# Reading the first sample's reciprocals from SBUF, and a new order of the copies around it

## The diff under test

In `normalise`, sample 0 waits for the landing of its piece and takes it from SBUF; samples 1 to 3 take the PSUM buffer as before. VectorE's `prepare` moves behind all four multiplies. ScalarE makes three copies per tile: the copy for sample 1 stands where that for sample 0 stood, and waits for the multiplies of the tile before alone. The last exponential (`exp1(n, 4)`) moves ahead of the first layer's exponential.

```diff
--- before.py
+++ after.py
@@ -388,9 +388,13 @@
             dve.tensor_scalar(field_d[:, :, :], field_d[:, :, :], sign, None, ALU.mult).then_inc(signed, 1)
 
             def normalise(m, b):
-                dve.wait_ge(spread1, GROUPS * m + b + 1)
+                if b == 0:
+                    dve.wait_ge(inv_in[0], 16 * (m + 1))
+                else:
+                    dve.wait_ge(spread1, (GROUPS - 1) * m + b)
                 part = e1[m % 2][:, b, :, :]
-                dve.tensor_tensor(part, part, inv_ps.unsqueeze(1).to_broadcast([P, NI, 2 * G1]),
+                inverse = inv_bc[:, 0, :] if b == 0 else inv_ps
+                dve.tensor_tensor(part, part, inverse.unsqueeze(1).to_broadcast([P, NI, 2 * G1]),
                                   ALU.mult).then_inc(norm1_ready, 1)
 
             def prepare(n):
@@ -453,12 +457,9 @@
                     for h in range(2):
                         dve.stream_shuffle(r1_dup[:, h, :], r1[:, :], [KH * h + k % KH for k in range(K)]).then_inc(r1_spread, 1)
                 if prev:
-                    normalise(n - 1, 0)
+                    for b in range(GROUPS):
+                        normalise(n - 1, b)
                 prepare(n)
-                if prev:
-                    normalise(n - 1, 1)
-                    normalise(n - 1, 2)
-                    normalise(n - 1, 3)
 
             for n in range(FIRST, LAST):
                 step(n)
@@ -492,10 +493,12 @@
                 act.activation(e1[n % 2][:, :, i, :], wide[:, :, 0:2 * G1], ACT.Exp).then_inc(exp1_ready, 1)
 
             def spread(m, b):
-                if b == 0:
+                act.wait_ge(inv_in[b], 16 * (m + 1))
+                if b == 1:
                     act.wait_ge(norm0_ready, min(m + 5, TILES))
-                act.wait_ge(inv_in[b], 16 * (m + 1))
-                need(act, norm1_ready, GROUPS * m + b)
+                    need(act, norm1_ready, GROUPS * m)
+                else:
+                    act.wait_ge(norm1_ready, GROUPS * m + b)
                 act.copy(inv_ps, inv_bc[:, b, :]).then_inc(spread1, 1)
 
             def step(n):
@@ -518,7 +521,7 @@
                 if here:
                     exp1(n, 0)
                 if prev:
-                    spread(n - 1, 0)
+                    spread(n - 1, 1)
                 if k is not None:
                     copy_z(k)
                 if here:
@@ -538,8 +541,6 @@
                     late = pt_ps[:, :, 1, :]
                     late = bass.AP(late.tensor, late.offset, [late.ap[0], late.ap[1], [K + 1, GROUPS], [GROUPS, FB]])
                     act.copy(dst[:, :, K:F, :].rearrange("p c f b -> p c b f"), late).then_inc(pooled_kept, 1)
-                if prev:
-                    spread(n - 1, 1)
                 if here:
                     exp1(n, 2)
                 if prev:
@@ -555,12 +556,12 @@
                     exp1(n, 3)
                 if prev:
                     spread(n - 1, 3)
+                if here:
+                    exp1(n, 4)
                 if tile(n + 4):
                     m = n + 4
                     act.wait_ge(args0_ready, m + 1)
                     act.activation(x0[m % 2], x0[m % 2], ACT.Exp).then_inc(exp0_ready, 1)
-                if here:
-                    exp1(n, 4)
 
             def copy_z(k):
                 if z0_tiles(k):
```

## What the kernel has to compute

```python
for wq, wk, wv, cw in params:              # two layers; F = 40 fields, K = 32, 200 outputs
    phi = jnp.einsum('bfk,bgk->bkfg', inputs * wk, res * wq)
    alpha = jax.nn.softmax(phi, axis=2)    # over the 40 fields f
    x = alpha * jnp.transpose(inputs * wv, (0, 2, 1))[:, :, :, None]
    res = jnp.einsum('bkc,cj->bjk', x.reshape(Bb, Kk, -1), cw[0])
```

## Where the time went without the edit

| what | value |
|---|---|
| time, median of 3 runs (lowest, highest) | 3010.71 us (3005.1, 3028.73) |
| profiled execution: its own time; its span | 2996.33 us; 2994.5 us |
| busy share: TensorE matmul, VectorE, ScalarE, GpSimd | 89%, 68%, 61%, 64% |
| multiply of a sample, L393: count, mean, idle before it | 512, 2237 ns, 559.3 us, behind the copy L499 |
| exponential, L492: count, mean | 640, 1497 ns |
| copy of reciprocals, L499: count, mean, idle before it | 512, 514 ns, 366.0 us, 212.8 of it behind L393 |
| chain that ended last: TensorE, VectorE, ScalarE | 45%, 24%, 15% |

### Its profile

How to read it: one execution, slowest core, us unless ns; L and a number is a source line. 1 busy time by engine, 2 the same in 40 slices (tenths; PEclk the granted TensorE clock), 3 DMA queues, 4 the chain that set the end, 5 groups by cost and what they waited for, 6 DMA issues and landing times.

```text
span 2994.5 us, 89650 instructions
## 1 busy us (share of the span) xinstructions
PE 2669.3 (89%) x40592; PEld 1968.7 (66%) x40592; DVE 2028.0 (68%) x1698; ACT 1833.9 (61%) x2138; POOL 1916.2 (64%) x984
## 2 busy tenths in 40 slices
PE   1689999899999999899999999999999999999976
PEld 1566676676766766666676767667676676767742
DVE  0477777677777777677777777767777777776650
ACT  0456666666666666666666666666666666666640
POOL 6868677566667777566567777757565666666410
PEclk9899999999999999999999999999999999999977
DMA  1011222222222222222222223222222222222232
GB/s 32 27 40 53 62 87 75 78 85 78 90 74 80 83 84 89 70 79 84 78 85 84 87 79 91 79 69 85 82 85 73 80 87 76 83 85 88 85 94 90
DMA packets 136297, 231.94 MB, mean 77 GB/s; under 512 B 16635, under 2 KB 103483, under 8 KB 135916
## 3 DMA queue, kind: packets, MB, share of 16 engines
q1 hardware_dynamic: 130796, 223.56, 24.7%
q0 software_dynamic: 5120, 2.63, 0.5%
HBM read 213.02 MB, written 13.11 MB: 76 GB/s over the span
## 4 chain that ended last, share of the span: by engine, by line
PE 45%; DVE 24%; ACT 15%; issue 8%; DMA 6%; POOL 3%; ACTq 0%; POOLq 0%
DVE e L393 20%; PE bank_r L634 17%; PE wide L650 7%; ACT e L492 6%; ACT bank_i L499 6%; PE wide L625 6%; PE bank_r L661 5%; PE bank_q L674 3%; DMA inv_bc<-inverse 3%; DMA inverse<-inv 2%; PE bank_q L682 2%; DVE best L420 2%; PE bank_q L691 2%; PE bank_z L703 1%; POOL rows L291 1%
## 5 line engine op out<-in xcount | busy, mean ns | idle before, releaser
L393 DVE TENSOR_TENSOR e<-e,bank_i 128x2000 f32<-128x2000 f32 x512 | 1145.1, 2237 | 559.3 <-ACT bank_i L499 559.3
L492 ACT ACTIVATE e<-wide 128x1600 f32<-128x1600 f32 x640 | 958.4, 1497 | 128.8 <-PE wide L650 127.2
L650 PE MATMUL wide<-xr,diag 32*128 32x200 f32 x10240 | 620.3, 356 | 99.5 <-ACT e L492 85.7
L634 PE MATMUL bank_r<-cw,x0t 128*128 128x200 f32 x3328 | 634.2, 342 | 3.3 <-ACT x0t L513 3.3
L650 PEld LDWEIGHTS wide<-xr,diag 32*128 32x128 f32 x10240 | 423.9, 185 | 294.2 <-ACT e L492 183.5
L661 PE MATMUL bank_r<-e,consts 128*32 128x200 f32 x10240 | 541.4, 340 | 70.6 <-ACT e L492 70.6
L634 PEld LDWEIGHTS bank_r<-cw,x0t 128*128 128x128 f32 x3328 | 555.8, 191 | 64.2 <-issue 60.3
L305 POOL TENSOR_TENSOR diag<-wd,consts 128x1280 f32<-128x1280 f32 x128 | 306.9, 2397 | 310.0 <-PE wide L650 309.7
L499 ACT COPY bank_i<-inv_bc 128x400 f32<-128x400 f32 x512 | 263.0, 514 | 366.0 <-DVE e L393 212.8
L674 PE MATMUL bank_q<-e,vsel 128*32 128x200 f32 x8192 | 458.3, 342 | 30.9 <-DVE e L393 30.8
L317 POOL TENSOR_TENSOR vsel<-vt,mask_w 128x320 f32<-128x320 f32 x128 | 103.4, 808 | 594.5 <-PE bank_q L682 594.5
(11 more groups left out here) (64 smaller groups left out, 1828.7 us busy)
## 6 DMA issues: line engine op xcount, KB each, us to landing
inv_bc<-inverse SPq DMA_DIRECT2D x512, 200.0 KB, 3.2
cw<-in_cw SPq DMA_DIRECT2D x320, 312.5 KB
inverse<-inv SPq DMA_DIRECT2D x128, 100.0 KB
rows<-in_tbl,ids_sb POOLq DMA_INDIRECT x160, 2.4
cw<-in_cw SPq DMA_DIRECT2D x1, 1200.0 KB, 6.2
e<-in_w SPq DMA_DIRECT2D x1, 800.0 KB
e<-in_w SPq DMA_DIRECT2D x1, 512.0 KB
consts<-in_consts SPq DMA_DIRECT2D x1, 156.0 KB, 2.3
```

What stands on the lines that cost most here:

```text
L393: dve.tensor_tensor(part, part, inv_ps.unsqueeze(1).to_broadcast([P, NI, 2 * G1]), ALU.mult).then_inc(norm1_ready, 1)
L492: act.activation(e1[n % 2][:, :, i, :], wide[:, :, 0:2 * G1], ACT.Exp).then_inc(exp1_ready, 1)
L634: last = pe.matmul(res_ps, x0t[:, c, :], cw0[:, c, :], start=c == 0, stop=c == TCHUNKS - 1)
L650: last = pe.matmul(wide[:, b, h * G1:(h + 1) * G1], diag[at_b, h, i, :, :].rearrange("p k f -> p (k f)"), xr[n % 2][at_b, h, :], start=Tru ...
```

## Forecast, written ahead of the run

The prediction took VectorE, ScalarE and TensorE taking turns in each step's second half as the bound. Gains of 43 us (unhindered steps) and 40 us (preparation), less some 13 us, gave 2940 us, range 2860 to 3015.

## On the chip

The edit saved 4.6% of the run time.

The changed kernel takes 2872.24 us (median; 2871.87 to 2877.57), against 3010.28 us before, taken beside it: a ratio of 0.9535, with a 95% interval of 0.9493 to 0.9577. The profiled spans are 2870.6 us and 2994.5 us, 123.9 us apart.

What follows compares the result with a forecast made beforehand.

Steps and rivals of the forecast that it cites:

- The multiply with two inputs in SBUF stands behind GpSimd's running multiply: VectorE's first-sample multiply: GpSimd's 2.88 us multiply starts 0.13 us ahead of the landing, so sample 0 ends at 1526.9, not 1524.1.
- About a quarter of the steps escape it: First multiply against GpSimd's start: a quarter of 128 steps taken as unhindered, 32 x 1.35 = 43 us won.
- A step in which the multiply stands behind GpSimd wins nothing: End of a step: fourth exponential at 1531.7, TensorE's tail at 1535.8 as before, so nothing won.
- An unhindered step wins 1.35 us: Second half of a step: fourth exponential near 1530.4, TensorE's tail near 1534.45 instead of 1535.8, 1.35 us less.
- The preparation brings 40 us and costs 13: VectorE's preparation behind the last multiply: about 2.5 us saved in each of 16 octets; 13 us lost standing before the reciprocal.
- A later reciprocal could make the first multiply meet the next GpSimd multiply: First multiply meeting GpSimd's 3.61 us multiply: about 3.5 us in one step of four, giving 3080 us; slower by over 1%: 0.16.

## Looking back

### Why the prediction was right in its direction and too small in its size

A step is the time from one of ScalarE's copies of the transposed tile to the next, one per tile; medians of it are over 116 steps, and so those of a step without preparation or a change of block.

The main cause of the gain is the order of two exponentials in ScalarE's list. With the last exponential of a step moved ahead of the first layer's, and nothing else, the kernel took 2906.48 us against 2996.03 us, 0.9689 of it; in the changed kernel, with this exponential alone put back, the ratio rose from 0.9535 to 0.9781. In TensorE's step it takes 0.85 us from the stretch behind the last scores (4.58 to 3.73 us), with either form of the copies. The second cause is the place of the preparation behind the four multiplies: added to the moved exponential, 2842.35 us, 64.1 us less. The part that names the change, the first sample's read from SBUF without ScalarE's copy, is a loss of 23.7 us: beside each other, the changed kernel took 2867.68 us and its form with the copies put back 2843.96 us.

Point by point:

- *Forecast 2940 us (2860 to 3015), faster.* It came to 2872 us, inside the range, but with a gain of 138 us where 70 were forecast.
- *The multiply with two inputs in SBUF stands behind GpSimd's running multiply.* Right. It took 4077 ns on average instead of 2237 ns, and 2284 ns when GpSimd's multiply was made to wait for it; with that wait added the kernel took 2815.86 us.
- *About a quarter of the steps escape it.* Too many. By the timeline it was over 2.4 us long in 101 of 116 steps, so about one step in eight escaped. And most of these did not escape the contention: in 12 of the 15 a GpSimd product began within 0.15 us of the multiply and stood in its place, nine times L336 (4.84 to 4.97 us instead of 2.88 us).
- *A step in which the multiply stands behind GpSimd wins nothing.* This step of the prediction failed. One tile's step with that wait in it fell from 20.97 to 20.46 us. The prediction moved the last scores 0.6 us later and let TensorE's tail take that up; they came 0.34 us later, and the tail became 0.85 us shorter, 3.73 instead of 4.58 us, by the moved exponential. With that exponential put back such steps lost 0.34 us (21.31 us). Of some 111 us won over the 116 steps (mean 21.81 to 20.85 us), about 58 are this half microsecond in every step, 12 more come from the 15 steps whose multiply did not wait, and the rest from steps with preparation or a change of block (worked out from the timelines).
- *An unhindered step wins 1.35 us.* Its size was right, its reason only in part, so the agreement is partly luck. Steps in which the multiply did not wait had a median of 19.66 us, 1.31 us less. The prediction put all of this down to the dropped copy and the early copy of sample 1. With the copies as changed and the last exponential put back, such steps had 19.99 us, 0.98 us less; with the copies as before and the exponential ahead, the median step has 20.13 us, 0.84 us less. The two gains overlap, and the prediction never priced the exponential by itself, although the 0.64 us wait of TensorE's last sums for it stood among its rows.
- *The preparation brings 40 us and costs 13.* About right for the kernel before, too small beside the moved exponential. In the kernel before, two steps of an octet's eight had medians of 21.58 and 23.14 us against 20.97 us: 2.78 us in each of 16 octets, an estimate of 44 us. With the preparation behind the multiplies one of the two was still 0.83 us longer than 20.13 us, which makes 13 us. But with the exponential ahead and the preparation left between the first two multiplies, the two had 23.66 and 22.29 us against 20.13 us, and moving the preparation then brought 64.1 us. No run moved the preparation with the exponential in its old place.
- *A later reciprocal could make the first multiply meet the next GpSimd multiply.* It did not. In the step of an octet where the preparation held the reciprocal longest, it began 0.84 us behind the last sums instead of 0.07 us (medians), and the multiply still ended 10.32 us into the step, as in the others: it had to wait for the same GpSimd multiply anyway. The longest of all 128 was 4.97 us.

GpSimd's own loss cost nothing that shows. Its multiply behind the normalisation grew from 3658 to 5307 ns, 211 us over 128 tiles, and the idle time before its later `diag` product fell from 310.0 to 125.8 us. TensorE's idle time behind that multiply, at its transposes, is 19.3 us in both kernels.

The Trainium skill, in "SBUF — State Buffer", section "Who interferes with whom", says that a VectorE instruction with two SBUF inputs contends with a GpSimd instruction that reads SBUF, and that the order of issue decides which of the two is blocked. The traces agree in both directions: 4.55 us for the multiply that began 0.43 us behind GpSimd's, and 2.79 us for a GpSimd product of 808 ns that began 0.12 us behind the multiply.

### What to carry to other kernels

Price each part of a change by itself, the small moves too: here one exponential moved in ScalarE's list was worth nearly four times what the part that names the change cost. A copy to PSUM that looks superfluous may be what keeps VectorE clear of GpSimd: 0.5 us on ScalarE bought off a wait of 1.84 us on average. If a copy is to go, place the GpSimd work around the operation first: with one wait added, the same read turned from 0.7% slower than the copy (0.9539 against 0.9470) to 0.9% faster (0.9400 against 0.9484).

### What the runs showed of the hardware

The wait lasts for the rest of one instruction and no longer: the multiply with two SBUF inputs took 2.24 to 4.97 us, and each one that stood, 109 of 128, ended 2.08 to 2.11 us behind the end of the GpSimd instruction that ran when it began, although the next GpSimd multiply stood right behind. GpSimd's next multiply began meanwhile and stood in its turn (5.62 us instead of 3.6 us). The multiplies with one input in PSUM ran beside it at 2.23 us, undisturbed. Unhindered, the read from SBUF is as fast as that from PSUM: 2.24 us for 2000 elements in either case.
